# Three small GpSimd fills of a scratch tile behind each group of seven gathers of the message stage

**Profiler page.** One profiled execution on the slowest core, in us unless ns is written; L12 is line 12 of the kernel. 1 busy time (PEld: TensorE's weight loads), 2 busy tenths in 40 slices (PEclk: granted clock), 3 DMA queues, 4 the chain that ended last, 5 costly groups with the idle time before them and its releaser, 6 DMA issues.

```text
span 1119.3 us, 11490 instructions
## 1 busy us (share of the span) xinstructions
PE 776.3 (69%) x3263; PEld 530.1 (47%) x3263; DVE 808.7 (72%) x2102; ACT 592.2 (53%) x1346; POOL 586.5 (52%) x519
## 2 busy tenths in 40 slices
PE   2545756656535999969985998299999997665300
PEld 2424544444333545535544998244545554565200
DVE  4489999889775998898974445579986554788800
ACT  2569998989784645636652232436455111355600
POOL 4667777777318888880000000678885000278774
PEclk9578787778655999999996556589999998655555
DMA  7285767474423233222232333213221000011110
GB/s 214 59 248 177 223 189 222 156 218 143 143 93 104 72 99 112 90 79 75 80 102 74 83 84 82 92 35 110 90 67 40 9 9 2 21 57 56 45 46 31
DMA packets 83375, 110.03 MB, mean 98 GB/s; under 512 B 13684, under 2 KB 66042, under 8 KB 83311
## 3 DMA queue, kind: packets, MB, share of 16 engines
q1 hardware_dynamic: 65087, 86.36, 24.6%
q0 software_dynamic: 15680, 21.55, 6.7%
q10 hardware_dynamic: 2544, 1.38, 0.6%
HBM read 74.94 MB, written 44.89 MB: 107 GB/s over the span
## 4 chain that ended last, share of the span: by engine, by line
PE 25%; POOL 24%; issue 24%; DVE 18%; ACT 4%; DMA 4%; SPq 1%; POOLq 0%; DVEq 0%
PE ps_y L566 17%; POOL xs L388 9%; POOL out L425 8%; DVE work L1033 7%; POOL xd L388 7%; DVE st L900 4%; PE ps_k L573 3%; ACT stage L667 3%; PE ps_t L552 1%; DVE st L890 1%; DVE stage L894 1%; DMA out<-stage 1%; DMA typB<-typ_rows 1%; DVE ys L951 1%; PE ps_y L505 1%
## 5 line engine op out<-in xcount | busy, mean ns | idle before, releaser
L667 ACT ACTIVATE stage<-stage,nm,rs 128x128 f32<-128x128 f32 x800 | 314.6, 481 | 63.0 <-DVE nm L885 63.0
L566 PE MATMUL ps_y<-work,wr 128*128 128x512 f32 (+1 forms) x784 | 319.1, 556 | 20.4 <-DVE work L1033 18.0
L1033 DVE SCALAR_TENSOR_TENSOR work<-typB,opT 128x896 f32<-128x896 uint8 x196 | 221.5, 1131 | 80.2 <-PE ps_y L566 79.9
L566 PEld LDWEIGHTS ps_y<-work,wr 128*128 128x128 f32 x784 | 143.8, 192 | 192.1 <-issue 97.2
L388 POOL DMA_INDIRECT xs<-h_table,posI x98 | 123.3, 1259 | 179.2 <-issue 178.0
L425 POOL DMA_INDIRECT out<-xd,outI x98 | 107.2, 1093 | 142.8 <-ACT xd L683 113.3
L388 POOL DMA_INDIRECT xs<-x_table,posI x98 | 132.8, 1355 | 67.0 <-DMA x_table<-xd 37.4
L388 POOL DMA_INDIRECT xs<-in_x,srcI x98 | 105.2, 1074 | 50.9 <-issue 29.0
L388 POOL DMA_INDIRECT xd<-in_x,dstG x98 | 103.6, 1057 | 30.6 <-issue 29.6
L890 DVE BATCH_NORM_STATS2 st<-stage 128x6 f32<-128x128 f32 x400 | 83.0, 278 | 19.6 <-ACT opT L631 11.7
L683 ACT ACTIVATE xd<-xd,nm,rs 128x128 f32<-128x128 f32 x196 | 78.4, 480 | 17.7 <-DVE nm L885 17.7
(11 more groups left out here) (184 smaller groups left out, 1045.4 us busy)
## 6 DMA issues: line engine op xcount, KB each, us to landing
stage<-in_x SPq DMA_DIRECT2D x39, 640.0 KB, 4.3
out<-stage SPq DMA_DIRECT2D x39, 640.0 KB, 3.0
x_table<-xd SPq DMA_DIRECT2D x14, 448.0 KB, 6.9
h_table<-work SPq DMA_DIRECT2D x14, 448.0 KB, 3.3
work<-in_src SPq DMA_DIRECT2D x13, 448.0 KB, 5.5
ys<-in_edge_attr SPq DMA_DIRECT2D x6, 896.0 KB, 8.8
sameB<-same_rows SPq DMA_DIRECT2D x42, 112.0 KB
typB<-typ_rows SPq DMA_DIRECT2D x28, 112.0 KB, 4.2
```

The costliest lines, as they stand in the source:

```text
L566: mm = pe.matmul(ps_y[:, u, lo:hi], wr[:, r, :], rows, start=(r == 0), stop=(r == R - 1))
L667: ins = a.activation(slot(c)[:, r, :], slot(c)[:, r, :], ACT.Identity, bias=nm[:, h, n:n + 1], scale=rs[:, h, n:n + 1])
L1033: STT(work[:, n % 2, :], typB[:, m % 2, :], float(r), opT[:, g % 2, :], ALU.is_equal, ALU.mult).then_inc(m_mask[j], 1)
```

**Starting point.**

| what | value |
|---|---|
| time, median of 3 runs | 1119.22 us |
| profiled execution, its time / its span | 1121.12 us / 1119.3 us |
| busy over the span: PE / DVE / ACT / POOL | 776.3 / 808.7 / 592.2 / 586.5 us |
| chain that ended last, by engine | PE 25%, POOL 24%, issue 24%, DVE 18% |
| source gathers of the message stage, 98 | 105.2 us, 1074 ns each |
| destination gathers of the message stage, 98 | 103.6 us, 1057 ns each |
| stretch 97 to 283 us: PE / DVE / ACT / POOL busy | 114.91 / 170.49 / 167.05 / 145.46 us of 186.00 |

**Reference program.**

```python
def _L0_gnn_ref(node_features, edge_features, src, dst, ...):
    h = node_features @ W_node.T + b_node
    e = edge_features @ W_edge.T + b_edge
    msg = (h[src] + e) @ W_msg.T + b_msg
    s = segment_sum(msg, dst, n)
    return s / maximum(deg, 1.0)[:, None]
...
x = _layernorm(x + _L0_gnn_ref(x, edge_attr_128, src, dst, ...))
x = _layernorm(x + _L1_gnn_ref(x, W, att_q, att_k, bias, [src, dst], edge_type_8))
```

**Patch.** A scratch tile `pause` of 128 x 224 bytes is added, and a semaphore `rested`. Behind each group of seven source gathers and behind each group of seven destination gathers of the message stage, GpSimd fills the scratch three times. Each fill waits until the fill before it is done. Nothing reads the scratch. That is 28 calls and 84 fills.

```diff
--- before.py
+++ after.py
@@ -110,6 +110,7 @@
         first = sb("first", [P, 1])
         tail = sb("tail", [P, 1])
         epsc = sb("epsc", [P, 1])
+        pause = sb("pause", [P, 224], U8)
         srcI = sb("srcI", [P, TL], I32)
         dstG = sb("dstG", [P, TL], I32)
         outI = sb("outI", [P, TL], I32)
@@ -192,7 +193,7 @@
         xs_in = [[sem(f"xs_in{j}{u}") for u in range(2)] for j in range(3)]
         xd_in = [sem(f"xd_in{u}") for u in range(2)]
         tab_out = [[sem(f"tab_out{j}{u}") for u in range(2)] for j in range(2)]
-        rows_out = sem("rows_out")
+        rows_out = sem("rows_out"); rested = sem("rested")
 
         consts = sem("consts"); fills = sem("fills")
         src_f = sem("src_f"); src_T = sem("src_T"); src_r = sem("src_r"); flags_f = sem("flags_f")
@@ -379,6 +380,15 @@
             nc.gpsimd.affine_select(out=identS[:], in_=identS[:], compare_op=ALU.not_equal, fill=1.0, base=1,
                                     pattern=[[-1, P + 2]], channel_multiplier=1).then_inc(consts, 1)
 
+            rests = [0]
+
+            def rest():
+                for _ in range(3):
+                    if rests[0]:
+                        pool.wait_ge(rested, rests[0])
+                    nc.gpsimd.memset(pause[:], 0).then_inc(rested, 1)
+                    rests[0] += 1
+
             def gather(g, buf, table, idx, sems, bound=None):
                 u = g % 2
                 if g >= 2:
@@ -396,6 +406,7 @@
                 elif g:
                     pool.wait_ge(a_scan, g - 1)
                 gather(g, xs, x, srcI, xs_in[0])
+                rest()
                 if g == 0:
                     pool.wait_ge(dst_r, 1)
                 elif g == 1:
```

**Forecast.** The prediction took GpSimd's issue of gathers to set the message stage's end: 22 calls x 1.45 us = 32 us, less a 1.59 us wait they fill, about 30 us added, so 1148 us, range 1135 to 1162 us.

**After the run.** Run time went up by 1.6%.

| | before | after |
|---|---|---|
| median of 10 runs | 1119.28 us | 1139.77 us |
| ratio after / before | | 1.0163, 95% interval 1.0132 to 1.0193 |
| profiled execution, its time / its span | 1121.12 / 1119.3 us | 1139.80 / 1138.0 us |
| GpSimd busy over the span | 586.5 us | 600.3 us |
| last source gather of the message stage, start | 282.71 us | 303.42 us |

The ratio and its interval compare all fast runs, and one run after the change (1147.51 us) was slow and is not in them, so they differ a little from the quotient of the medians, 1.0183.

What follows compares the result with a forecast made beforehand.

Steps and rivals of the forecast that it cites:

- GpSimd's queue sets the end of the message stage: Message stage: the issue of gathers on GpSimd sets the end; the chain leaves it only at 282.71 us.
- 22 of the 28 calls count: Message stage: four calls vanish in the 8.08 us wait, two lie off the path; the other 22 cost 32 us.
- One call at 1.45 us: GpSimd's queue: three fills (0.81 us), two waits between them (0.50 us), about 0.15 us before the first.
- VectorE gets idle time and gives none back: From 97 to 283 us VectorE, busy 170.49 of 186.00 us, gains idle time, but its work still waits for rows.
- The way to the other side: Middle of message stage: VectorE at 92% busy sets the pace, GpSimd's lead absorbs fills; about 1120 us (within 0.5%: chance 0.07).
- The second way to a smaller loss: GpSimd's fills: bytes may fill faster than 4-byte elements, 0.12 us a fill, sum 20 us; called likelier, no chance given.

**Why the prediction was right, and where its sum was too large.**

The prediction was 1148 us in a range of 1135 to 1162 us; it came out at 1139.77 us, slower by 1.63% (1.32% to 1.93%).

- **That GpSimd's queue sets the end of the message stage, so that each fill there is paid in full: right, and the main cause of the outcome.** GpSimd's queue took 195.05 us for groups 3 to 12 before and 214.61 us after, 19.56 us more; the fills in it are 19.71 us, its gaps grew by 1.66 us and its gathers took 1.81 us less. The same 84 fills behind the gathers of the later stages, where GpSimd is not what the others wait for, left the time at 0.996 of before. Twice as many fills a call made the kernel 3.55% slower, against 1.63%.
- **That 22 of the 28 calls count and those in the first two groups and at the end don't: right.** Calls in the first two groups and behind the last destination gathers alone left the kernel at 0.9994 (0.9968 to 1.0020). Before the change GpSimd waited 8.08 us for VectorE's running sums ahead of group 2, and with it the wait shrank to 6.42 us; the gathers behind it started 0.59 us later. The call behind the last source gathers was not tried alone.
- **One call at 1.45 us: this is the term that was too large, and it is the whole miss.** The prediction took a call as three fills of 0.27 us, two waits of 0.25 us between them and 0.15 us ahead of the first, and its sum was 22 x 1.45 = 32 us, less a wait of 1.6 us that the fills would use up. Measured, a call adds 0.98 us on average (0.84 us ahead of destination gathers, 1.12 us ahead of source gathers), and 22 x 0.98 us, less the 0.98 us by which the last of GpSimd's early waits shrank, is 20.6 us. The medians differ by 20.5 us, and the ratio makes it 18.2 us (14.8 to 21.6 us). The fill was sized well, 0.27 us against 0.284 us. The wait between two fills was taken from one instruction at the very start of the kernel, another operation, that waited for five fills and stood idle 0.25 us; between two fills of the change it is 0.064 us. That is 2 x 0.19 = 0.37 us a call. The 0.15 us ahead of the first fill came from no row, and it isn't there: the fills start where the gather ends, and the 0.30 us gap that would have followed the gather is 0.16 or 0.44 us behind the fills, 0.30 us on average, so that the gaps add nothing. In all 0.37 + 0.15 - 0.04 = 0.48 us a call, 10 us for the 22, the distance from the sum's 30 us to 20.5 us.
- **That VectorE gets idle time and gives none back: right in the main.** For the same 558 instructions it was busy 170.49 us of 186.00 us before and 171.15 us of 204.40 us after. From the start of the last source gather (20.71 us later) to the positions for the next stage (19.22 us later) 1.5 us were recovered: that gather took 4.26 instead of 4.99 us from its start to its landing, and the work from there to VectorE's last running sums 17.2 instead of 18.0 us. Why these two were shorter wasn't tried.
- **The way to the other side, that VectorE sets the pace and a lead of GpSimd takes up the fills, so that the time stays at 1120 us: it didn't happen.** From 80 us to the end of the stage GpSimd met no wait for another engine after the change either, and 19.71 us of fills lengthened its queue by 19.56 us. Doubling the fills fits this (another 21.5 us, known to about 5 us, after 18.2 us), but is the weaker test: in that kernel the used-up early waits added and shorter gathers took away. The second way to a smaller loss was that bytes are filled faster than 4-byte elements, 0.12 us a fill, with a sum of 20 us. That number is near the one measured, but by luck: the term that was too large was the waits, and the fill was not short. 224 bytes a partition took 0.284 us where 195 elements of 4 bytes took 0.25 us and one column 0.10 us, a time by elements. The Trainium skill ("VectorE: DVE Perf Modes", section "Zero memsets can be issued as uint32 (trn2)") says of VectorE that a fill takes a cycle an element whatever the type; the fills of GpSimd go the same way in these rows.

**What to carry to other kernels.**

Before pricing something that is added to an engine's queue, find out whether that queue sets the pace: look for rows with no wait for another engine over the whole stage, and for the chain leaving the engine at the stage's end. Price it then from what it does to the distance between its neighbours, not by adding busy time and gaps, since an instruction can start inside a gap that was there already. And take the cost of a wait from a pair of instructions like those that you add: the one that waited here for five fills at the kernel's start stood idle 0.25 us, where the added ones stood 0.064 us.

**What the runs showed that was not expected.**

**Gathers are longer beside some VectorE instructions, and fills beside fewer of them.** A gather takes 0.94 us to issue, but in the kernel before, in each group from 97 us on, one takes 2.0 to 2.2 us, one 1.6 to 2.2 us and one 1.2 us. The kernel before, timeline of both engines:

```profile
103.80 0.94 POOL L388 DMA_INDIRECT xs<-in_x,srcI  x1 [0.30 <-issue]
104.75 1.49 DVE L894 TENSOR_TENSOR stage<-stage,relu_row 128x1280 f32<-128x1280 f32 x1 [0.52 <-ACT stage L667]
105.05 2.01 POOL L388 DMA_INDIRECT xs<-in_x,srcI  x1 [0.30 <-issue]
107.36 0.94 POOL L388 DMA_INDIRECT xd<-in_x,dstG  x1 [0.30 <-issue]
```

The gather that starts under the addition of L894 is 1.06 us longer. Of the 29 gathers over 1.1 us that start from 97 to 283 us in the kernel before, every one overlaps one of three instructions of VectorE: the addition of L894 (10), the running sums of L951 (9), or the comparison of L829 with the short ones just before it (10); and none of the ten additions in the stretch is without such a gather. The Trainium skill ("GPSIMD Engine Reference", section "Key points") says that GpSimd shares its interfaces to the on-chip memory with VectorE and contends with instructions that have two inputs there or run in a 2-port mode. The trace agrees for the gathers, with L894 and L951, which have two such inputs. For the fills it doesn't. The kernel with six fills, timeline of all engines:

```profile
147.36 1.49 DVE L906 TENSOR_TENSOR stage<-stage,relu_row 128x1280 f32<-128x1280 f32 x1 [0.53 <-ACT stage L679]
147.37 2.01 POOL L389 MEMSET pause<- 128x224 uint8 x6
149.81 0.95 POOL L398 DMA_INDIRECT xs<-in_x,srcI  x1 [0.44 <-issue]
```

Six fills take the usual 2.01 us though the addition covers 1.48 us of them. The same holds for the other call under an addition in this kernel (2.02 us at 241.35 us), and for the calls beside the running sums alone. Beside the comparison (L841 here) it doesn't: of the 168 fills two, which start while it runs, take 0.64 us instead of 0.28 us, and their calls 2.38 us:

```profile
135.15 2.38 POOL L389 MEMSET pause<- 128x224 uint8 x6
```

A long addition or running sum that falls on fills instead of on a gather so stretches nothing. This fits the sums over groups 3 to 12: what the gathers took above 0.945 us each was 18.1 to 18.4 us in the two kernels with no fill there, and 11.40 us with six fills a call, all on one chip. It was not tried by itself. With three fills of one column (128x1) a call, which cover little, it was 12.09 us as well, so the cover alone doesn't explain it; that the phase between the two engines matters is likely and not shown.

**One instruction of VectorE stood for about 10 us in five of the six kernels.** In the second stage GpSimd copies a bias row over the groups of `xs`, ten copies in a row. The kernel before, timeline of both engines:

```profile
492.18 10.41 DVE L1033 SCALAR_TENSOR_TENSOR work<-typB,opT 128x896 f32<-128x896 uint8 x1 [0.22 <-PE ps_y L566]
...
492.84 8.80 POOL L414 COPY xs<-relu_row 128x896 f32<-128x896 f32 x10
```

This instruction, VectorE's masking, takes 1.08 us in the median; here it ended 0.95 us after the last copy, and TensorE's weight load waited 9.47 us for it. In the kernel with fills of one column it was another small instruction, ahead of a masking, that stood so (10.37 us). With the 84 fills in the later stages the copies started at 503.40 us and fell differently. That kernel, timeline of GpSimd, and VectorE's masking in the same stretch:

```profile
502.46 0.99 POOL L389 MEMSET pause<- 128x224 uint8 x3
503.40 16.37 POOL L424 COPY xs<-relu_row 128x896 f32<-128x896 f32 x12
```

```profile
505.41 3.59 DVE L1044 SCALAR_TENSOR_TENSOR work<-typB,opT 128x896 f32<-128x896 uint8 x2
510.73 1.77 DVE L1044 SCALAR_TENSOR_TENSOR work<-typB,opT 128x896 f32<-128x896 uint8 x1
```

Here the two engines took turns: twelve copies took 16.37 us, but the maskings beside them took under 2 us each, and TensorE's longest wait for one was 2.7 us instead of 9.5 us. That may be why this kernel came out 0.4% (0.1% to 0.7%) under the kernel before; no run isolated it. In the kernel after, the stall is still there, 9.80 us at 506.38 us against 10.41 us, so it has at most 0.6 us of part in the difference that this study explains.
